# The product for delta taken from the residual with a centred weight

## What was changed

The transpose and the delta product are taken from x1, the residual, and not from its norm. The weight wxd is centred over the 256 channels (its mean is subtracted), so that the product with x1 equals the product with x1 minus its mean. The bias row is loaded to all partitions and multiplied by a diagonal matrix of the deviations; the sum in bank 6 is thus the wanted one times the deviation, and the two reads of it multiply by rstd. The copy of the transposed x1 is ScalarE's. xn2, its transpose and the B/C product remain, behind the delta product. One run of 9 idle matmuls becomes 2, and x1c moves back in VectorE's list.

```diff
 # loads: bdt [1, D] -> [P, D], by partition_broadcast, behind bo and bout
 # TensorE
-            pe.wait_ge(sig["wxd_in"], 16)
+            pe.wait_ge(sig["wxd_c_ready"], 1)
             pe.wait_ge(sig["wdt_in"], 16)
             for c in range(DC):
-                last = pe.matmul(bank(3, D, c * D), wxdT[:, c * P:(c + 1) * P], wdt[:], start=True, stop=True)
+                last = pe.matmul(bank(3, D, c * D), wxd_c[:, c * P:(c + 1) * P], wdt[:], start=True, stop=True)
 ...
+            keep_awake(2, 1)
+            pe.wait_ge(sig["x1_ready"], 1)
+            for c in range(DC):
+                last = pe.transpose(bank(0, P, c * P), x1[:, c * P:(c + 1) * P], ident)
+            last.then_inc(sig["x1_turned"], 1)
+            keep_awake(WARM[3], 1)
+            pe.wait_ge(sig["wc_ready"], 1)
+            pe.wait_ge(sig["x1T2_ready"], 1)
+            two(bank(6, D), lambda k: x1T[:, k, :], lambda k: wc[:, k, :], stop=False)
             pe.wait_ge(sig["bdt_in"], 16)
-            pe.wait_ge(sig["ones_set"], 1)
-            pe.matmul(bank(6, D), ones[:], bdt[:], start=True, stop=False)
-            keep_awake(WARM[2], 1)
+            pe.wait_ge(sig["dev_ready"], 1)
+            pe.matmul(bank(6, D), dev[:], bdt[:], start=False, stop=True).then_inc(sig["dt_summed"], 1)
             pe.wait_ge(sig["xn2_ready"], 1)
             for c in range(DC):
                 last = pe.transpose(bank(0, P, c * P), xn2[:, c * P:(c + 1) * P], ident)
             last.then_inc(sig["xn2_turned"], 1)
-            keep_awake(WARM[3], 1)
-            pe.wait_ge(sig["wc_ready"], 1)
+            pe.wait_ge(sig["x1b_ready"], 1)
+            pe.matmul(bank(7, D), ident, x1b[:], start=True, stop=False).then_inc(sig["skip_summed"], 1)
             pe.wait_ge(sig["xn2T_ready"], 1)
-            two(bank(6, D), lambda k: xn2T[:, k, :], lambda k: wc[:, k, :], start=False).then_inc(sig["dt_summed"], 1)
             pe.wait_ge(sig["wx_in"], 16)
             two(bank(5, 2 * NS), lambda k: xn2T[:, k, :], lambda k: wx_bc[:, k, :]).then_inc(sig["bc_summed"], 1)
-
-            pe.wait_ge(sig["x1b_ready"], 1)
-            pe.matmul(bank(7, D), ident, x1b[:], start=True, stop=False).then_inc(sig["skip_summed"], 1)
 # ScalarE, behind the conversion of k2 to w2 and ahead of wout_c
+            act.wait_ge(sig["wxd_in"], 16)
+            act.activation(wxd_c[:], wxdT[:], ACT.Copy, scale=-1.0 / D, accum_out=wxd_mean[:]).then_inc(sig["wxd_mean"], 1)
+            act.wait_ge(sig["wxd_mean"], 1)
+            act.activation(wxd_c[:], wxdT[:], ACT.Identity, bias=wxd_mean[:]).then_inc(sig["wxd_c_ready"], 1)
 ...
-            inverse_deviation(1)
+            act.wait_ge(sig["x1_turned"], 1)
+            act.copy(x1T[:].rearrange("p c n -> p (c n)"), bank(0, D)).then_inc(sig["x1T2_ready"], 1)
+            act.wait_ge(sig["var2_ready"], 1)
+            act.activation(lnv[:, 1:2], mv[:, 1, 1:2], ACT.Ln, bias=eps[:, 0:1]).then_inc(sig["ln2_ready"], 1)
+            act.wait_ge(sig["ln2_ready"], 1)
+            act.activation(std2[:], lnv[:, 1:2], ACT.Exp, scale=0.5).then_inc(sig["std2_ready"], 1)
+            act.activation(rstd[:, 1:2], lnv[:, 1:2], ACT.Exp, scale=-0.5).then_inc(sig["rstd2_ready"], 1)
 # VectorE
-            layernorm(1, bank(2, D), "attn_summed", xn2[:], keep=x1[:])
-            dve.wait_ge(sig["bout_c_ready"], 1)
-            dve.scalar_tensor_tensor(x1c[:], x1[:], mv[:, 1, 0:1], bout_c[:], ALU.subtract, ALU.add) \
-                .then_inc(sig["x1c_ready"], 1)
-            dve.wait_ge(sig["xn2_turned"], 1)
-            dve.tensor_copy(xn2T[:].rearrange("p c n -> p (c n)"), bank(0, D)).then_inc(sig["xn2T_ready"], 1)
-
+            dve.wait_ge(sig["attn_summed"], 1)
+            dve.tensor_copy(x1[:], bank(2, D)).then_inc(sig["x1_ready"], 1)
+            dve.wait_ge(sig["x1_ready"], 1)
+            statistics(1, x1[:])
+            dve.wait_ge(sig["std2_ready"], 1)
+            dve.tensor_scalar(dev[:], ident, std2[:], None, ALU.mult).then_inc(sig["dev_ready"], 1)
+            dve.wait_ge(sig["rstd2_ready"], 1)
+            dve.tensor_scalar(xn2[:], x1[:], mv[:, 1, 0:1], rstd[:, 1:2], ALU.subtract, ALU.mult) \
+                .then_inc(sig["xn2_ready"], 1)
 ...
             dve.wait_ge(sig["dt_summed"], 1)
-            dve.tensor_scalar(sp[:], bank(6, D), SP_CAP, None, ALU.min).then_inc(sig["sp_min"], 1)
+            dve.tensor_scalar(sp[:], bank(6, D), rstd[:, 1:2], SP_CAP, ALU.mult, ALU.min).then_inc(sig["sp_min"], 1)
+            dve.wait_ge(sig["xn2_turned"], 1)
+            dve.tensor_copy(xn2T[:].rearrange("p c n -> p (c n)"), bank(0, D)).then_inc(sig["xn2T_ready"], 1)
             dve.wait_ge(sig["bc_summed"], 1)
             dve.tensor_copy(bc[:], bank(5, 2 * NS)).then_inc(sig["bc_ready"], 1)
             dve.wait_ge(sig["sp_ln"], 1)
-            dve.tensor_tensor(delta[:], bank(6, D), sp[:], ALU.max).then_inc(sig["delta_ready"], 1)
+            dve.scalar_tensor_tensor(delta[:], bank(6, D), rstd[:, 1:2], sp[:], ALU.mult, ALU.max) \
+                .then_inc(sig["delta_ready"], 1)
 ...
             dve.tensor_copy(r_rows[:], bank(1, D)).then_inc(sig["rows_ready"], 1)
+            dve.wait_ge(sig["bout_c_ready"], 1)
+            dve.scalar_tensor_tensor(x1c[:], x1[:], mv[:, 1, 0:1], bout_c[:], ALU.subtract, ALU.add) \
+                .then_inc(sig["x1c_ready"], 1)
```

More of the change, by code:

```diff
@@ L61 @@
 scores_ready max_ready exp_done inv_ready probs_ready p_turned last_turned pT_hi pT_lo last_ready z_summed zT_ready
-o_summed oT_ready attn_summed x1_ready stats2_ready var2_ready ln2_ready rstd2_ready xn2_ready x1b_ready
+o_summed oT_ready attn_summed x1_ready stats2_ready var2_ready ln2_ready std2_ready rstd2_ready xn2_ready x1b_ready x1_turned x1T2_ready dev_ready wxd_mean wxd_c_ready
 xn2_turned xn2T_ready dt_summed bc_summed bc_ready sp_min sp_exp sp_ln delta_ready du_ready rows_summed rows_ready first_logs last_logs skip_summed r_summed rT_ready
@@ L138, in perceiver_block @@
         wdt = sb("wdt", [RANK, D])
-        bdt = sb("bdt", [1, D])
+        bdt = sb("bdt", [P, D])
+        wxd_c = sb("wxd_c", [RANK, D])
+        wxd_mean = sb("wxd_mean", [RANK, 1])
+        std2 = sb("std2", [P, 1])
         wout = sb("wout", [P, DC, D])
@@ L187, in perceiver_block @@
         r_rows = sb("r_rows", [P, D])
+        dev, x1T = in_probs([("dev", [P, P], F32), ("x1T", [P, DC, P], F32)])
         bc = sb("bc", [P, 2 * NS])
@@ L279, in _ @@
             loads += [(wv[:], "wv"), (wo[:], "wo"), (masks_all[:], "tri"), (wxdT[:], "wxd"), (wdt[:], "wdt"),
-                      (bdt[:], "bdt"), (wx_bc[:], "wx"), (wout[:], "wout"), (k1[:], "k1"), (k0[:], "k0"), (k2[:], "k2")]
+                      (wx_bc[:], "wx"), (wout[:], "wout"), (k1[:], "k1"), (k0[:], "k0"), (k2[:], "k2")]
             for dst, src in loads:
                 sync.dma_start(dst, ins[src]).then_inc(sig[f"{src}_in"], 16)
-            for dst, src in ((bo, "bo"), (bout, "bout")):
+            for dst, src in ((bo, "bo"), (bout, "bout"), (bdt, "bdt")):
                 sync.dma_start(dst[:], ins[src].partition_broadcast(P)).then_inc(sig[f"{src}_in"], 16)
@@ L1125, in repeated_inputs @@
         "wx": by_partition(wx[:, RANK:]), "wxd": wx[:, :RANK].T, "wdt": a["L0_attn_W_dt"],
-        "bdt": a["L0_attn_b_dt"][None], "wout": by_partition(a["L0_attn_W_out"]),
+        "bdt": a["L0_attn_b_dt"], "wout": by_partition(a["L0_attn_W_out"]),
         "k0": by_partition(a["L0_ffn_k0"]), "k1": by_partition(a["L0_ffn_k1"]), "k2": by_partition(a["L0_ffn_k2"])}
```

## What the kernel has to compute

```python
x = x + xattn(layernorm(x), ctx_1024, ...)          # 16 heads, 257 keys
x = x + attn(layernorm(x), ...)                     # the selective scan below
x = x + ffn(layernorm(x), ...)                      # weights of +1 and -1

def attn(x, W_x, W_dt, b_dt, A_log, D, W_out, b_out):
    A = -exp(A_log)
    x_dbl = x @ W_x                                 # 256 -> 64 + 16 + 16
    delta, B, C = x_dbl[..., :64], x_dbl[..., 64:80], x_dbl[..., 80:]
    delta = softplus(delta @ W_dt + b_dt)
    y = selective_scan(x, delta, A, B, C, D)        # x here is the second norm's output
    return y @ W_out + b_out
```

## Baseline

| | |
|---|---|
| time, median of 2 runs | 109.95 us (109.42 to 110.49) |
| profiled execution | 108.08 us, span of the slowest core 106.3 us (cores 103.8 to 106.3) |
| busy share PE, DVE, ACT, POOL | 84%, 62%, 56%, 27% |
| chain that ended last, by engine | PE 60%, DVE 17%, ACT 9%, DMA 6% |

### Its profile

How to read it: one execution, slowest core, us unless ns; L and a number is a source line. 1 busy time by engine, 2 the same in 40 slices (tenths; PEclk the granted TensorE clock), 3 DMA queues, 4 the chain that set the end, 5 groups by cost and what they waited for, 6 DMA issues and landing times.

```text
span 106.3 us, 1790 instructions; the slowest of 8 cores (103.8 to 106.3 us)
## 1 busy us (share of the span) xinstructions
PE 89.7 (84%) x656; PEld 75.5 (71%) x656; DVE 65.9 (62%) x151; ACT 59.1 (56%) x136; POOL 29.1 (27%) x30
## 2 busy tenths in 40 slices
PE   5919696960978999899999999977797999999990
PEld 2309596950868998799898884642665998789990
DVE  1310256595586779997871777568657891385651
ACT  4200072925883896589999901039839971474540
POOL 1000004262395089990000009099500000000000
PEclk9995899999999999999999999999999999999999
DMA  3799989998999418300000000000000000000001
GB/s 78 32 345 254 299 278 353 344 327 258 338 338 154 39 34 265 133 3 0 6 0 0 0 0 0 0 6 0 0 0 0 0 0 0 0 6 0 0 0 49
DMA packets 4169, 10.46 MB, mean 98 GB/s; under 512 B 577, under 2 KB 1474, under 8 KB 3650
## 3 DMA queue, kind: packets, MB, share of 16 engines
q1 hardware_dynamic: 4162, 10.36, 34.6%
HBM read 10.23 MB, written 0.13 MB: 98 GB/s over the span
## 4 chain that ended last, share of the span: by engine, by line
PE 60%; DVE 17%; ACT 9%; DMA 6%; POOL 2%; issue 2%; SPq 1%; DVEq 0%
PE ps L380 14%; PE ps L646 6%; DMA wq<-in_wq 6%; PE ps L372 6%; PE ps L578 5%; PE ps L373 5%; PE ps L495 3%; PE ps L599 3%; PE ps L417 3%; PE ps L455 3%; DVE probs L927 3%; DVE driven L1034 2%; PE ps L387 2%; ACT probs L707 2%; PE ps L673 2%
## 5 line engine op out<-in xcount | busy, mean ns | idle before, releaser
L707 ACT ACTIVATE probs<-ps,neg_max 128x257 f32<-128x257 f32 x16 | 7.8, 488 | 7.3 <-DVE neg_max L918 7.2
L302 POOL TENSOR_TENSOR ctxT_lo<-ctxT_raw,ctxT_hi 128x516 fp32r<-128x516 f32 x4 | 5.2, 1310 | 21.0 <-ACT ctxT_hi L739 21.0
L698 ACT CAST qk_hi<-ps 128x512 fp32r<-128x512 f32 x8 | 4.2, 598 | 11.2 <-PE ps L417 11.2
L944 DVE SCALAR_TENSOR_TENSOR zT<-last_probs,rows,ps 128x256 f32<-128x256 f32 x16 | 7.0, 476 | 5.1 <-PE ps L380 5.0
L578 PE MATMUL ps<-driven,tri_b 128*128 128x256 f32 x32 | 7.7, 384 | 1.5 <-DVE driven L1034 1.5
L387 PE MATMUL ps<-idle 128*128 128x512 bf16 x24 | 7.8, 468 | 1.2 <-DVE idle L873 1.2
L380 PE MATMUL ps<-ctxT_hi,qk_hi 128*128 128x258 f32 x32 | 7.2, 306 | 1.8 <-POOL ctxT_lo L302 1.8
L578 PEld LDWEIGHTS ps<-driven,tri_b 128*128 128x128 f32 x32 | 5.8, 190 | 3.8 <-issue 3.2
L646 PE MATMUL ps<-h,w 128*128 128x256 f32 x64 | 8.1, 283 | 0.1
L646 PEld LDWEIGHTS ps<-h,w 128*128 128x128 f32 x64 | 7.7, 188 | 0.5 <-DVE h L1081 0.3
L455 PE MATMUL ps<-consts,probs 128*128 128x128 f32 x32 | 5.0, 277 | 3.4 <-DVE probs L927 3.4
(11 more groups left out here) (147 smaller groups left out, 234.8 us busy)
## 6 DMA issues: line engine op xcount, KB each, us to landing
ctxT_raw<-in_ctxT SPq DMA_DIRECT2D x4, 258.0 KB, 10.6
wq<-in_wq SPq DMA_DIRECT2D x2, 512.0 KB, 7.6
wkT<-in_wk SPq DMA_DIRECT2D x2, 512.0 KB, 8.8
ctx_raw<-in_ctx SPq DMA_DIRECT2D x4, 256.0 KB, 10.7
wv<-in_wv SPq DMA_DIRECT2D x1, 1024.0 KB, 13.4
wo<-in_wo SPq DMA_DIRECT2D x1, 1024.0 KB, 16.4
k<-in_k SPq DMA_DIRECT2D x1, 1024.0 KB, 16.8
a_rows<-in_a_rows SPq DMA_DIRECT2D x1, 1024.0 KB, 7.0
```

The costliest lines, as they stand in the source:

```text
L302: pool.tensor_tensor(lo[:, b], raw[:, b], hi[:, b].bitcast(F32), ALU.subtract) \
L707: last = act.activation(probs[u % PB][:, gi, 0:SK], bank(2 * (u % 2) + gi, SK), ACT.Exp, bias=neg_max[:, u % PB, gi:gi + 1], accum_out=row ...
L944: last = dve.scalar_tensor_tensor(zT[:, c, half * H // 2:(half + 1) * H // 2, b * L:(b + 1) * L], last_probs[u % 2][:].rearrange("p (h q) ...
```

## Forecast, written ahead of the run

The prediction took TensorE to bound the kernel around the change, through a chain of waits and then one serial passage to softplus. Its terms, +2.0 - 1.25 + 0.1 = +0.85 us, gave 110.8 us, range 109.4 to 112.2.

## On the chip

Change in run time: +3.0%.

The changed kernel takes 111.82 us (median, 110.31 to 114.24) against 108.88 us of the kernel before, run beside it: ratio 1.0295, 95% interval 1.0224 to 1.0366. It is slower. The time lies in the forecast's range, but the slowdown is beyond the 2% within which it was called likeliest.

A forecast was written before the change was run, and what follows sets the result against it.

The forecast's parts named there:

- The early wait: Ahead of the norm: TensorE's delta-weight product waits for ScalarE's two centring passes, with other work queued behind; +2.0 us.
- The clock should hold: At TensorE's early wait: granted clock stays 1.00, as after a 2.70 us wait before; no cost booked.
- The passage behind the attention: From the attention's end to delta: about 4.75 us against 6.00, booked as -1.25 us.
- The minimum that opens softplus: Behind the attention: the delta minimum starts 1.6 us earlier, at 3.0 us against 4.64 after the attention's end.
- the products with x1: Behind the attention, after x1's copy, transposes and ScalarE's copy: two products, 1.14 us before, done by 2.5 us.
- the step with the deviation's product: Between the two products and the delta minimum: the deviation's product ends at 3.0 us, from 2.5.
- the copy of xn2's transpose, the B/C product and its copy: Between minimum and delta: the transposed copy follows on VectorE, then product about 0.5 us and copy 0.2; delta waits.
- x1c's new place behind delta: On VectorE: x1c, about 0.48 us, fills the wait for the first decay; +0.1 us at most.
- The case that it named for more than 2% slower: Full early stall, B/C product and ScalarE's queue eat the gain, x1c costs its pass: about 112.5 us; slower 0.21.

## Afterwards

### Why the prediction was right in direction and wrong in size

**The main cause.** The new centring of wxd stands behind a conversion of 1.8 us in ScalarE's list, and TensorE, which takes its work in order and was the bottleneck there, waited 1.92 us for it. Then its granted clock fell to half, and the last weighted context and the first half of the projection took 4.74 us and not 3.14. With the centring put alone into the kernel before, the time was 111.74 us against 108.33, ratio 1.0394 (1.0282 to 1.0505); the changed kernel with the centring moved ahead of that conversion took 107.25 us against 107.63, ratio 0.9959 (0.9917 to 1.0001).

**The early wait, booked at +2.0 us: right.** On every core the product started 3.17 us after ScalarE's last copy of the probabilities and not 1.15, that is +2.02 us, and nothing later took it back.

**"The clock should hold": the step that failed.** The prediction booked nothing for the clock, because one core's timeline of the kernel before showed TensorE going on at 1.00 after a wait of 2.70 us. But that was one core of eight. Core 0 of the same run has the same wait:

```profile
23.48 0.66 PE L455 MATMUL ps<-consts,probs 128*128 128x128 f32 x4 [2.68 <-DVE probs L927]
```

Between 20 and 32 us, where that wait lies, the view by stretches reads, for cores 0 and 5 (the third number from the end is the granted clock):

```profile
20.00:32.00 12.00, 9.06 (x62) 8.61 (x61) 7.74 (x23) 6.86 (x22) 5.02 (x5) 0.86 0.96 319
```

```profile
20.00:32.00 12.00, 7.71 (x60) 6.84 (x58) 8.99 (x23) 7.97 (x25) 6.52 (x5) 1.00 0.99 316
```

Cores 0, 2 and 4 stood at 0.86 there, and on each the clock fell to 0.50 behind that wait of 2.68 to 2.71 us (on core 0 it reads 0.50 from 25 to 28 us); core 5 was the one that had been read. In the changed kernel the clock fell behind the new wait on all eight cores, and since TensorE was the bottleneck there, seven of them lost 1.6 us (13.55 - 9.95 - 2.02) and one, whose stretch from 53 to 66 us reads 0.74, lost 3.2. With eight idle matmuls in that wait the product began just as late, the clock stayed at 1.00 on all eight cores and the 1.6 us were back. The Trainium skill, page "TensorE: Matmul & The Clock Gate", section "Part 1: The HAM clock gate", says that the clock has the two levels of 1.2 and 2.4 GHz and that the gate goes by how busy TensorE has been; this trace agrees, with 0.50 from 60 to 62 us behind the wait, and 1.00 where the wait was filled. The section "HAM oscillation" of that page tells of a burst that starts at the low rate after a wait for its operands; here the low rate came only after work had begun again, 1.9 us after on the slowest core (58.8 against 56.91) and 0.2 to 2.1 us after on the eight, and it is the measurement that counts.

**The passage behind the attention, booked at -1.25 us: mis-sized.** With the delta product taken from x1, ahead of the norm, the way from VectorE's first read of the attention's sum to delta went from 5.96 to 4.98 us, -1.0. The minimum that opens softplus came 1.27 us earlier (3.33 us after that read against 4.60) and not 1.6: from the end of the products with x1 to the minimum, the step with the deviation's product, booked at about 0.5 us, took 0.76, and those products ended about 0.1 us later than booked. From the minimum to delta it took 1.64 us against 1.36, since the copy of xn2's transpose, the B/C product and its copy now stand between; that the forecast had seen.

**x1c's new place behind delta, booked at +0.1 us at most: right.** From delta to the first driven states it took 3.65 us, 3.62 before.

**The sum.** 2.02 + 1.6 - 1.0 + 0.03 = +2.65 us on most cores, 2.4%, and more on a core whose clock stays low for longer; measured were 2.95% (2.24 to 3.66). The forecast of +0.85 us lacked the clock and 0.25 us of the passage. That 111.82 us lies in its range of 109.4 to 112.2 us is luck: it was built on 109.95 us for the kernel before, which took 108.88 us beside the changed one. Measured was a rise of 2.94 us, and the upper end of the range stood for one of 2.25 us. The case that it named for more than 2% slower, a gain eaten by the B/C product, x1c and ScalarE's queue, gave 112.5 us, near to what was measured, but by another way than the one that the runs show: that passage took 4.98 us, a gain of 1.0 us, in every variant that has it.

### What to carry to other kernels

A small preparation hung on another engine's list costs by its place there: before a product is made to depend on it, look at what that engine does just ahead, and put the preparation in front of long work that nobody needs yet. A wait in the midst of a run of matmuls can cost twice, once as the wait and once as a lower clock behind it; book both, and look at the granted clock of all cores at similar waits, not of one. Moving a step out of a gap may lay bare a wait that it had covered, as the 0.62 us for zT here.

### What the runs showed of the hardware

The clock's fall is not the same from core to core. After the same wait of about 1.9 us it fell on eight cores of eight in the changed kernel, but on five of eight with the centring alone in the kernel before, where three cores went on at 1.00; on single cores its cost was 3.2 us and not 1.6. The length of the wait alone does not decide it: with the centring alone, the cores whose clock held had waited 1.94 to 1.99 us and those whose clock fell 1.94 to 2.00, and in the kernel before a wait of 2.68 to 2.72 us took the clock down on three cores of eight. What does decide it stays open. With the product moved behind the first half of the projection, a wait of 0.62 us in this stretch left the clock at 1.00 on all eight cores; no run tried a length between that and 1.9 us. What is shown besides is that eight idle matmuls, 1.90 us of TensorE, were enough to keep it at 1.00 on all eight cores.
